# Softmax exponentials twice as wide, and a layer-norm step moved to ScalarE, in an eight-core attention and FFN layer

### What does this kernel compute?

```python
# x: (4, 2048, 2048), 16 heads of 128, FFN hidden size 8192
def attn(x):
    q = (x @ w_q.T).reshape(B, S, H, Hd)
    k = (x @ w_k.T).reshape(B, S, H, Hd)
    v = (x @ w_v.T).reshape(B, S, H, Hd)
    scores = jnp.einsum('bqhd,bkhd->bhqk', q, k) * scale
    p = jax.nn.softmax(scores, axis=-1)
    o = jnp.einsum('bhqk,bkhd->bqhd', p, v).reshape(B, S, D)
    return o @ w_o.T
def ffn(x):
    gate = jnp.einsum('bsd,hd->bsh', x, w_gate)
    up = jnp.einsum('bsd,hd->bsh', x, w_up)
    return jnp.einsum('bsh,dh->bsd', jax.nn.silu(gate) * up, w_down)
x = x + layernorm(attn(layernorm(x)))
x = x + layernorm(ffn(layernorm(x)))
```

### Which lines change?

In stage C one exponential reads both PSUM halves, 2048 columns, after every second score tile; the semaphore that counts exponentials goes from 16 to 8 a head, and the waits on it are recounted. In stage A the normalisation (x - mean) * rstd is done on ScalarE as x * rstd + (-mean * rstd), with the bias computed by one more small VectorE operation.

```diff
@@ stage A, for each of 16 tiles
         w("v", vI, vI.n)
+        op("v", lambda e, par=par, M=M, RS=RS: e.tensor_scalar(
+            stat(par, 7), stat(par, M),
+            stat(par, RS), -1.0, ALU.mult, ALU.mult), (vI, 1))
+        w("s", vI, vI.n)
         if tc >= 2:
-            w("v", tTR, tc - 1)
-        op("v", lambda e, slot=slot, par=par, M=M, RS=RS: e.tensor_scalar(
+            w("s", tTR, tc - 1)
+        op("s", lambda e, slot=slot, par=par, RS=RS: e.activation(
             Bv(OFM + slot * 2048, [(1, 2048)]),
             Fv(XS0 + slot * 2048, [(1, 2048)]),
-            stat(par, M), stat(par, RS), ALU.subtract, ALU.mult), (vXA, 1))
+            AF.Identity, bias=stat(par, 7), scale=stat(par, RS)), (vXA, 1))
@@ stage C, keys of the next head
-                    w("t", sE, 16 * (h - 1) + 15)
+                    w("t", sE, 8 * h)
@@ emit_scores_tc
             elif tc == 1:
                 if h >= 1:
-                    w("t", sE, 16 * h)
+                    w("t", sE, 8 * h)
             else:
-                w("t", sE, 16 * h + tc - 1)
+                w("t", sE, 8 * h + tc // 2)
...
-            r = tc // 4
-            w("s", tS, 16 * h + tc + 1)
-            w("s", tRd, 4 * h + r)
-            op("s", lambda e, tc=tc, pair=pair: e.activation(
-                Bv(PTR + (tc % 4) * 1024, [(1, 1024)]),
-                Pv(pair * 1024, [(1, 1024)]),
-                AF.Exp, bias=Fv(ST + 17, [(1, 1)]), scale=QK), (sE, 1))
+            if tc % 2 == 1:
+                r = tc // 4
+                w("s", tS, 16 * h + tc + 1)
+                w("s", tRd, 4 * h + r)
+                op("s", lambda e, tc=tc: e.activation(
+                    Bv(PTR + ((tc - 1) % 4) * 1024, [(1, 2048)]),
+                    Pv(0, [(1, 2048)]),
+                    AF.Exp, bias=Fv(ST + 17, [(1, 1)]), scale=QK), (sE, 1))
@@ emit_round_consume
-            w("t", sE, 16 * h + 4 * (r + 1))
+            w("t", sE, 8 * h + 2 * (r + 1))
```

More of the change, by code:

```diff
@@ L147, in build_nc @@
     sRB = C("sRB")
+    sSm = C("sSm")
     sSil = C("sSil")
@@ L472, in build_nc @@
         if qc == 0:
-            w("t", sE, 256)
+            w("t", sE, 128)
             w("t", vO, 16)
@@ L688, in build_nc @@
     marks["G"] = {e: len(l) for e, l in ops.items()}
-    assert tKV.n == 128 and tS.n == 256 and sE.n == 256 and tRd.n == 64
+    assert tKV.n == 128 and tS.n == 256 and tRd.n == 64
     assert tQ.n == 16 and sQe.n == 16 and sKV.n == 128 and vO.n == 16
@@ L693, in build_nc @@
     assert tTR.n == 16 and vA.n == 16 and vXA.n == 16 and tT3.n == 8 and vA3.n == 8
-    assert tVt.n == 32 and vVt.n == 32 and vRc.n == 16 and tRB.n == 16 and sRB.n == 16
+    assert tVt.n == 32 and vVt.n == 32 and tRB.n == 16 and sRB.n == 16 and sE.n == 128
     cut = marks[_STOP_AFTER]
```

### Where does the old version spend its time?

The page is one execution under the profiler, slowest core; times in us unless marked ns, Lnnn a source line. Parts: engine busy times, 40 slices in busy tenths (PEclk is TensorE's granted clock), DMA queues, the critical chain, the costliest instruction groups (busy, mean ns, idle before and its releaser), DMA issues.

```text
span 3130.4 us, 27012 instructions; the slowest of 8 cores (3116.1 to 3130.4 us)
## 1 busy us (share of the span) xinstructions
PE 2539.8 (81%) x11424; PEld 1087.6 (35%) x11424; DVE 501.7 (16%) x416; ACT 543.7 (17%) x621; POOL 158.3 (5%) x269
## 2 busy tenths in 40 slices
PE   1189777777777777777796999999999999999970
PEld 1144222222222222222333444444444444444430
DVE  5610111111111111111464000000000000000012
ACT  2211333232332233222221000000000000000011
POOL 0000000000000000000000000000000001111000
PEclk9999999999998999999877999999999999999995
DMA  4343000000000000005333444444444445555578
GB/s 128 108 81 61 14 17 18 14 14 14 14 14 14 14 14 14 14 7 82 80 108 74 75 78 77 74 79 77 74 78 77 74 68 78 73 72 74 74 111 151
DMA packets 67621, 186.32 MB, mean 60 GB/s; under 512 B 4912, under 2 KB 37680, under 8 KB 62256
## 3 DMA queue, kind: packets, MB, share of 16 engines
q0 software_dynamic: 64048, 159.43, 31.0%
q1 hardware_dynamic: 3456, 25.17, 2.6%
HBM read 302.06 MB, written 25.17 MB: 105 GB/s over the span
## 4 chain that ended last, share of the span: by engine, by line
PE 71%; DVE 9%; ACT 7%; issue 5%; DMA 5%; another core or an unknown queue 2%; ACTq 0%; DVEq 0%; POOL 0%; POOLq 0%
PE ps L582 14%; PE ps L593 14%; PE ps L639 12%; PE ps L323 8%; PE ps L338 7%; ACT abf L387 6%; PE ps L399 5%; PE ps L410 4%; PE ps L283 4%; DVE abf L431 3%; DVE afp L189 2%; DMA x2s<-afp 2%; DMA abf<-wd 2%; PE ps L379 1%
## 5 line engine op out<-in xcount | busy, mean ns | idle before, releaser
L639 PE MATMUL ps<-abf 128*128 128x512 bf16 x2048 | 445.7, 380 | 18.1 <-DMA abf<-wd 8.3
L582 PE MATMUL ps<-abf 128*128 128x512 bf16 x2048 | 457.5, 382 | 3.1 <-DVE abf L552 3.1
L593 PE MATMUL ps<-abf 128*128 128x512 bf16 x2048 | 455.4, 381 | 0.0
L387 ACT ACTIVATE abf<-ps,afp 128x1024 bf16<-128x1024 f32 x256 | 264.8, 1112 | 242.6 <-PE ps L410 220.0
L639 PEld LDWEIGHTS ps<-abf 128*128 128x128 bf16 x2048 | 199.4, 98 | 264.4 <-issue 29.2
L582 PEld LDWEIGHTS ps<-abf 128*128 128x128 bf16 x2048 | 201.5, 98 | 248.4 <-issue 14.3
L593 PEld LDWEIGHTS ps<-abf 128*128 128x128 bf16 x2048 | 201.1, 98 | 243.9 <-issue 9.8
L379 PE MATMUL ps<-abf 128*128 128x512 bf16 x512 | 152.4, 384 | 148.5 <-ACT abf L387 148.5
L323 PE MATMUL ps<-abf 128*128 128x512 bf16 x1024 | 251.4, 411 | 1.3 <-ACT abf L289 1.3
L338 PE MATMUL ps<-abf 128*128 128x512 bf16 x1024 | 223.6, 379 | 0.0
L608 DVE TENSOR_TENSOR abf<-afp,ps 128x1024 bf16<-128x1024 f32 x64 | 78.2, 1222 | 815.5 <-PE ps L593 815.5
(11 more groups left out here) (63 smaller groups left out, 954.4 us busy)
## 6 DMA issues: line engine op xcount, KB each, us to landing
abf<-wg POOLq DMA_DIRECT2D x64, 512.0 KB, 5.1
abf<-wu POOLq DMA_DIRECT2D x64, 512.0 KB, 5.1
abf<-wd POOLq DMA_DIRECT2D x64, 512.0 KB, 5.7
afp<-xb SPq DMA_DIRECT2D x24, 1024.0 KB, 6.4
abf<-wq POOLq DMA_DIRECT2D x16, 512.0 KB, 5.2
abf<-wk POOLq DMA_DIRECT2D x16, 512.0 KB, 6.2
abf<-wv POOLq DMA_DIRECT2D x16, 512.0 KB, 6.1
abf<-wo POOLq DMA_DIRECT2D x4, 2048.0 KB, 35.4
```

The lines of the kernel that those rows point to most:

```text
L387: op("s", lambda e, tc=tc, pair=pair: e.activation(Bv(PTR + (tc % 4) * 1024, [(1, 1024)]), Pv(pair * 1024, [(1, 1024)]), AF.Exp, bias=Fv(S ...
L582: op("t", lambda e, slot=slot_g, kc=kc, half=half, gb=gb: e.matmul(Pv(gb * 512 + half * 512, [(1, 512)]), Bv(W3 + slot * 2048 + kc * 128, ...
L593: op("t", lambda e, slot=slot_u, kc=kc, half=half, ub=ub: e.matmul(Pv(ub * 512 + half * 512, [(1, 512)]), Bv(W3 + slot * 2048 + kc * 128, ...
L639: op("t", lambda e, hc=hc, qc=qc, i=i, base=base, j=j: e.matmul(Pv(qc * 512, [(1, 512)]), Bv(GMAP[hc] + qc * 128, [(1, 128)]), Bv(base + i ...
```

### How fast was the old version?

| | |
|---|---|
| profiled execution, its own time | 3131.97 us |
| its span on the slowest core | 3130.4 us |
| fastest timed run; median of three | 3125.74 us; 3489.19 us |
| TensorE busy | 2539.8 us, 81% |
| ScalarE busy | 543.7 us, 17% |
| VectorE busy | 501.7 us, 16% |
| exponentials, L387 | 256 of 1024 columns, 264.8 us |
| chain that ended last: TensorE, VectorE, ScalarE | 71%, 9%, 7% |

### What happened to the run time?

Change in run time: +7.5%.

The changed kernel takes 3369.43 us (median; fastest run 3355.67), the kernel before 3132.58 us on the same occasion (fastest 3124.04). The ratio is 1.0749, 95% interval 1.0705 to 1.0793: slower by 7.5%. The profiled execution took 3366.04 us with a span of 3364.5 us.

The account below looks back on a forecast made before the run. The prediction took the turn-taking of TensorE and ScalarE in the softmax part as the bound. It summed 3130 + 85 (lost overlap) + 16 (first stage) + 45 (clock) to about 3275 us, range 3205 to 3375.

Parts of the forecast that it names:

- What bounds it: Softmax part: TensorE and ScalarE take turns; a round of four score tiles is 4.13 us exponentials plus 4.48 us ScalarE waiting.
- Lost alternation: Softmax rounds: next score matmuls start only after the wide exponential; 1.33 us more a round, about 85 us in 64 rounds.
- First layer norm: First stage: normalisation moves from VectorE to ScalarE, VectorE still waits for transposes; about 1 us for 16 tiles, 16 us.
- The clock: Softmax rounds: thin TensorE stretches lower the clock, about 1.6 us lost each in half to two thirds of 48 rounds, 45 us.
- 48 other rounds: Softmax rounds other than each head's last, out of 64; half to two thirds were counted as losing the clock, 45 us.
- way to the other side: Softmax part: score matmuls keep running under wide exponentials, only 0.31 us a round counts; about 3126 us; chance of faster 0.03.
- every round at low clock: Softmax part: case in which all rounds lose their clock and the sums stay slow; some 3380 us.
- 3231 us: Whole kernel: the forecast time if no round lost its clock.

### Why the prediction had the direction right and the size too small

The kernel became 7.5% slower, from about 3130 to 3365 us of span. The main cause is that a 2048-column exponential takes both PSUM halves at once, so that scores and exponentials no longer alternate: TensorE and ScalarE wait for each other in turn, and TensorE, waiting 2.2 us twice a round, falls to half clock. Both parts are shown. With two narrow exponentials put back but the wide one's waits kept, the kernel took 3382 us against 3356 with wide ones: the waits make the loss, not the instruction. With TensorE's waits filled by matmuls on zeros and everything else left, it took 3220 us instead of 3356. Filling the waits of the kernel before gained about 15 us, so of the 230 us lost, 114 to 126 are the clock's; 90 to 100 are the lost alternation, and 16 are the first layer norm. (The ranges come from two ways of working it out: the times of the kernels with filled waits, and the busy times of the matmuls.)

- **What bounds it: right.** The forecast read from the timeline that ScalarE and TensorE take turns and that a round of four score tiles is 4.13 us of exponentials and 4.48 us of matmuls. The attention stage carries 213.9 of the 234.1 us.
- **Lost alternation, forecast 85 us: slightly low.** It priced a round at 1.33 us more; with the waits filled, so at full clock, a round of the new order lasts 10.17 us, 1.56 us more than the old 8.61, which is 100 us in 64 rounds. The wide exponential lasts 1.97 us, not 1.91, and the stall between two of them 1.32 us, not 1.2; the 0.44 us more ahead of each round's first exponential came out as forecast (ScalarE waits 4.92 us there against 4.48).
- **First layer norm, forecast 16 us: right, 16.3.** The normalisation on ScalarE takes 2.09 us against 1.35 on VectorE, and VectorE, which it frees, still waits for the transposes that follow it: 71.3 us in all instead of 35.5.
- **The clock, forecast 45 us: the step that failed.** It had "half to two thirds of the 48 other rounds" lose the clock, at 1.6 us each, the price of eight sum matmuls at half clock, and gave no reason for that share. In the trace all 64 rounds lost it. For the sums alone the term came out near, by luck: they are busy 199.2 us instead of 146.0, 53 us more, which is all 48 other rounds at about 1.1 us rather than half of them at 1.6. But the forecast let only the sums pay. With the waits filled the scores are busy 45 us less and the values 13 us less; in the kernel before, both together had lost only some 5 us to the clock. So scores and values pay another 53 us that the forecast put at nothing, and the key matmuls 7 (258.7 instead of 251.4 us): about 114 us in all, where the forecast had 45. The kernel before did not show this: there the low clock fell on the sums of a head's last round, 3.49 us instead of 1.89, and the values behind them ran at full clock again.
- **The forecast's way to the other side**, score matmuls that still run under the wide exponential, did not come about: ScalarE waits 1.32 us for every second one, because no PSUM half is free.

The sum was 3275 us with a range of 3205 to 3375; the measured median of 3369 lies at its upper edge, and the forecast growth of 145 us is about 60% of the measured one. For every round at low clock the forecast named 3380 us, which is near; but its own terms do not add up to that, since 3231 us and 48 rounds at 1.6 us give 3308.

The Trainium skill, "TensorE: Matmul & The Clock Gate", section "HAM oscillation — how this bites in real kernels", describes a kernel whose matmuls come in short bursts between waits and whose clock falls again in every tile. This case's trace shows the same pattern with shorter waits: after two waits of 2.2 us with 1.02 us of matmuls between them, the granted clock of the next 5.4 us is 0.50. The section's waits are for a DMA and last about 3 to 5 us; here they are for ScalarE.

### What carries over to other kernels?

Before making an instruction wider, ask which buffer it now holds whole: two halves that were used in turn become one, and the time saved on the exponentials (27 us here) is small beside the overlap that is given up (90 to 100 us). When a change lengthens TensorE's waits, ask for every group of matmuls behind them, not only the first, whether it may run at half clock; here it was 71% of the sums, 40% of the scores and 12% of the values. Matmuls on zeros in the waits are a cheap way to find out which part of a loss is the clock: here they brought 136 of 230 us back at once. Fill the kernel before as well, since it may lose clock too; here it gained 15 us.

### What did the runs show that had not been expected?

- With waits of only 2.2 us and 1.02 us of score matmuls between them the clock fell: 0.50 granted in the next stretch, and 0.81 on the mean of the attention stage against 0.93 before.
- Adding 1024 matmuls to the changed kernel made it 4% faster (3356 to 3220 us).
- Filling the waits of the later rounds in the kernel before gained 0.5% and not the 0.8% that it had been seen to lose in a head's last round: in 7 to 13 of the 16 heads, by core, the first round, whose waits were not filled, lost its clock instead.
- An Identity pass of ScalarE over 2048 columns of fp32 took 2.09 us with scale and bias read from SBUF, the exponential over 2048 columns of PSUM 1.97 us, and a Square over 2048 columns of SBUF 1.91 us.
